# First half's expert results: a writing gather, an accumulating gather, and the residual rows added from scratch

**Profile.** How to read it: one execution, slowest core, us unless ns; L and a number is a source line. 1 busy time by engine, 2 the same in 40 slices (tenths; PEclk the granted TensorE clock), 3 DMA queues, 4 the chain that set the end, 5 groups by cost and what they waited for, 6 DMA issues and landing times.

```text
span 1115.9 us, 20343 instructions
## 1 busy us (share of the span) xinstructions
PE 1060.0 (95%) x6338; PEld 916.8 (82%) x6338; DVE 776.9 (70%) x1725; ACT 393.6 (35%) x770; POOL 424.9 (38%) x400
## 2 busy tenths in 40 slices
PE   5999999999999998996799899999999999999995
PEld 3899989999999997865578688888888888877874
DVE  5678787888787767754564777777777777763745
ACT  3546363555446464421211222222222222442300
POOL 2845453554446332045753100000011010088876
PEclk8999999999999999897999999999999999999998
DMA  9264573556367455425745436534354251265556
GB/s 265 97 213 130 165 246 120 176 140 226 129 201 189 148 180 153 144 72 185 215 150 170 156 119 222 170 127 145 106 194 159 84 194 50 79 134 86 77 89 141
DMA packets 113588, 168.61 MB, mean 151 GB/s; under 512 B 17104, under 2 KB 87376, under 8 KB 113360
## 3 DMA queue, kind: packets, MB, share of 16 engines
q1 hardware_dynamic: 93136, 120.09, 35.3%
q0 software_dynamic: 20352, 47.23, 15.5%
HBM read 96.14 MB, written 71.14 MB: 150 GB/s over the span
## 4 chain that ended last, share of the span: by engine, by line
PE 77%; POOL 7%; issue 6%; DMA 3%; another core or an unknown queue 2%; SPq 1%; DVE 1%; POOLq 0%; ACT 0%; DVEq 0%; ACTq 0%
PE wide L552 19%; PE wide L1933 18%; PE bank L552 11%; PE bank L1933 9%; PE wide L1415 4%; POOL first_half L1346 3%; PE bank L1958 3%; POOL x_second L1346 2%; PE bank L643 1%; PE bank L1926 1%; PE wide L1475 1%; PE bank L1415 1%; PE wide L1499 1%; DMA lora<-in_expert_lora 1%
## 5 line engine op out<-in xcount | busy, mean ns | idle before, releaser
L1933 PE MATMUL wide<-expert_ring,xsT 128*128 x642 | 171.9, 404 | 2.3 <-DVE xsT L2022 1.5
L1933 PEld LDWEIGHTS wide<-expert_ring,xsT 128*128 128x128 f32 x642 | 114.4, 190 | 22.8 <-issue 2.9
L1991 ACT ACTIVATE gsT<-bank 128x512 fp32r<-128x512 f32 x71 | 42.5, 599 | 243.0 <-PE bank L1958 243.0
L1816 POOL DMA_DIRECT2D expert_ring<-experts_scratch x24 | 17.2, 718 | 270.0 <-DVE slots_h L2040 192.4
L2034 DVE TENSOR_TENSOR slots_h<-wide,expert_bias 128x512 f32<-128x512 f32 x71 | 49.1, 691 | 69.2 <-PE wide L1933 68.9
L1364 POOL DMA_INDIRECT slot_rows_scratch<-ring,slot x64 | 68.3, 1067 | 56.2 <-DVE slot L1761 32.2
L535 POOL TENSOR_TENSOR folded_matrix<-fold,folded_matrix 128x512 fp32r<-128x512 f32 x48 | 64.2, 1344 | 42.6 <-ACT folded_matrix L729 39.7
L552 PE MATMUL wide<-xnT,w 128*128 128x512 f32 x234 | 60.3, 399 | 0.0
L552 PE MATMUL wide<-xnT,pT 128*128 128x512 f32 (+2 forms) x288 | 59.2, 351 | 0.0
L1933 PEld LDWEIGHTS bank<-expert_ring,gsT 128*128 128x128 f32 x432 | 56.1, 189 | 3.5 <-issue 0.3
L532 POOL TENSOR_TENSOR rsa<-vea,half 128x1 f32<-128x1 f32 x32 | 21.3, 666 | 97.6 <-DVE vea L911 96.6
(11 more groups left out here) (285 smaller groups left out, 2551.9 us busy)
## 6 DMA issues: line engine op xcount, KB each, us to landing
experts_scratch<-folded_matrix SPq DMA_DIRECT2D x24, 1024.0 KB, 5.3
expert_ring<-experts_scratch POOLq DMA_DIRECT2D x24, 1024.0 KB, 6.1
raw<-in_expert_weights SPq DMA_DIRECT2D x24, 512.0 KB, 7.5
xs_ring<-slot_rows_scratch SPq DMA_DIRECT2D x71, 128.5 KB, 2.1
slot_results_scratch<-ys_ring SPq DMA_DIRECT2D x71, 128.0 KB, 2.1
slot_rows_scratch<-zeros SPq DMA_DIRECT2D x23, 385.5 KB, 7.5
ring<-xn_scratch SPq DMA_DIRECT2D x16, 514.0 KB
xn_scratch<-u SPq DMA_DIRECT2D x16, 512.0 KB, 7.4
```

The costliest lines, as they stand in the source:

```text
L1933: ins = mm(o, parts[i], moving, start=(first and q == 0), stop=(last and q == 2))
L1991: return nc.scalar.activation(o, i, ACT.Copy)
```

**Starting point.**

| | before |
|---|---|
| median of 3 runs | 1112.42 us (1111.38 to 1112.49) |
| profiled execution, own time | 1117.55 us |
| its span | 1115.9 us |
| PE busy | 1060.0 us (95%) |
| DVE busy | 776.9 us (70%) |
| POOL (GpSimd) busy | 424.9 us (38%) |
| software DMA queue (GpSimd's) | 47.23 MB, 15.5% |
| hardware DMA queue (SyncE's) | 120.09 MB, 35.3% |

**Task.**

```python
x = x + attn0(xn) + ffn0(xn)              # layer 0
xn = layernorm(x)
scores = softmax(xn @ Wg.T)
w, idx = top_k(scores, 2); w = w / w.sum(-1)
gates = (one_hot(idx, 8) * w[..., None]).sum(1)
h1, h3 = lora_in(xn, W1, ...), lora_in(xn, W3, ...)
y = einsum('te,ted->td', gates, lora_out(silu(h1) * h3, W2, ...))
out = x + attn1(xn) + y
```

**Patch.** The load of the first half's rows into `zx` (`LZ`) is gone. The first gather of a first-half tile writes `zx` instead of accumulating into it; the second accumulates. A new GpSimd unit `ZA`, one for every four tiles, waits for their gathers and then adds the rows of `x2` to `zx` by an accumulating transfer; `SZ` waits for that transfer. The waits on the experts' buffers move from `LZ` to the first gather. In GpSimd's list `YS:13` comes behind `GZ1:15`, and `ZA:3` between `YS:13` and `YS:15`.

```diff
--- before.py
+++ after.py
@@ -1063,13 +1063,13 @@
     """,
     "gpsimd": """
         GX0:0 GX0:1 GX0:2 GZ0:0 GX1:0 GZ0:1 GX1:1 GZ0:2 GX1:2 GZ1:0 GX0:3 GX0:4 GX0:5 GX1:3 GZ0:3 GX0:6 GZ1:1
-        GZ0:4 GX1:4 GZ0:5 GX0:7 GX1:5 GX1:6 GZ1:2 GZ1:3 GX0:8 YS:1 GX1:7 GZ1:4 GX0:9 GZ0:6 GX0:10 GX1:8
-        GZ1:5 GZ0:7 GZ0:8 GX1:9 GZ1:6 GZ0:9 GZ1:7 YS:3 GX1:10 GX0:11 GX0:12 GZ1:8 GX0:13 YS:5 GZ0:10 
-        GZ1:9 GZ0:11 GX1:11 GZ0:12 GZ1:10 YS:7 GX0:14 GX1:12 GZ1:11 GX0:15 YS:9 GZ1:12 GX1:13 GX1:14 GZ0:13
-        GZ0:14 GX1:15 YS:11 GZ0:15 GZ1:13 YS:13 GZ1:14 GZ1:15 YS:15
+        GZ0:4 GX1:4 GZ0:5 GX0:7 GX1:5 GX1:6 GZ1:2 GZ1:3 GX0:8 YS:1 GX1:7 GZ1:4 GX0:9 ZA:0 GZ0:6 GX0:10 GX1:8
+        GZ1:5 GZ0:7 GZ0:8 GX1:9 GZ1:6 GZ0:9 GZ1:7 YS:3 GX1:10 GX0:11 ZA:1 GX0:12 GZ1:8 GX0:13 YS:5 GZ0:10 
+        GZ1:9 GZ0:11 GX1:11 GZ0:12 GZ1:10 YS:7 GX0:14 GX1:12 GZ1:11 GX0:15 YS:9 GZ1:12 ZA:2 GX1:13 GX1:14 GZ0:13
+        GZ0:14 GX1:15 YS:11 GZ0:15 GZ1:13 GZ1:14 GZ1:15 YS:13 ZA:3 YS:15
     """,
     "sync": """
-        LX:0 LZ:0 LZ:1 LX:1 SZ:0 SX:0 SZ:1 SX:1 SX:2 SZ:2 SZ:3 SX:3 EN:0
+        LX:0 LX:1 SZ:0 SX:0 SZ:1 SX:1 SX:2 SZ:2 SZ:3 SX:3 EN:0
     """,
 },
 )
@@ -1209,7 +1209,7 @@
 
     B0, Q0, H0, T0 = (half * NB * n for n in (1, 4, 2, TPB))
     if half:
-        z_in, z_stored = [sem(f"first_half_in{b}") for b in range(NB)], sem("first_half_stored")
+        z_in, z_stored = [sem(f"first_half_in{q}") for q in range(2 * NB)], sem("first_half_stored")
         added = {n: [sem(f"added_{n}_{t}") for t in range(4)] for n in ("z", "x")}
     else:
         chosen, slots_ready, ranks_ready = sem("experts_chosen"), sem("slots_ready"), keep["ranks_ready"]
@@ -1317,11 +1317,6 @@
                     sp.wait_ge(t_done, T_AT[("UT", TPB // 2 - 1)] + 1)
                 sp.dma_start(ring[i][:], scr["xn1"][pair].rearrange("(t p) k d -> p t (k d)", p=P)
                              ).then_inc(ring_in[i], 16)
-            elif kind == "LZ":
-                if n == 0:
-                    sp.wait_ge(*before["rows_out"])
-                    before["experts_in"](sp)
-                sp.dma_start(zx[:, n, :, :], x2_b[n]).then_inc(z_in[n], 16)
             elif kind == "EN":
                 for q4 in range(2 * NB - 1):
                     sp.wait_ge(stored[q4], 16 * (half + 1))
@@ -1329,8 +1324,7 @@
                 sp.wait_ge(z_stored, 16 * 2 * NB)
             elif kind == "SZ":
                 b, rows_of = n // 2, slice(n % 2 * 4, n % 2 * 4 + 4)
-                for t in range(4 * n, 4 * n + 4):
-                    sp.wait_ge(*all_added("z", t))
+                sp.wait_ge(z_in[n], 16)
                 sp.dma_start(out_b[b][:, rows_of, :], zx[:, b, rows_of, :]).then_inc(z_stored, 16)
 
         return unit
@@ -1343,8 +1337,12 @@
 
             if k or t >= 4:
                 pool.wait_ge(added[name][t % 4], 16 * (TOPK * (t // 4) + k))
-            nc.gpsimd.indirect_dma_start(out=target, out_offset=None, in_=scr["ys"], in_offset=index(k, tile_at),
-                                         bounds_check=SLOTS - 1, compute_op=ALU.add).then_inc(added[name][t % 4], 16)
+            if name == "z" and not k:
+                nc.gpsimd.indirect_dma_start(out=target, out_offset=None, in_=scr["ys"], in_offset=index(k, tile_at),
+                                             bounds_check=SLOTS - 1).then_inc(added[name][t % 4], 16)
+            else:
+                nc.gpsimd.indirect_dma_start(out=target, out_offset=None, in_=scr["ys"], in_offset=index(k, tile_at),
+                                             bounds_check=SLOTS - 1, compute_op=ALU.add).then_inc(added[name][t % 4], 16)
 
         chosen_first = []
 
@@ -1373,9 +1371,16 @@
             elif kind in ("GZ0", "GZ1"):
                 if n == 0:
                     before["results_stored"](pool)
-                if kind == "GZ0" and n % TPB == 0:
-                    pool.wait_ge(z_in[n // TPB], 16)
+                if kind == "GZ0" and n == 0:
+                    pool.wait_ge(*before["rows_out"])
+                    before["experts_in"](pool)
                 add_rows(zx[:, n // TPB, n % TPB, :], n, int(kind[2]), n, "z")
+            elif kind == "ZA":
+                b, rows_of = n // 2, slice(n % 2 * 4, n % 2 * 4 + 4)
+                pool.wait_ge(stored[n], 16)
+                for t in range(4 * n, 4 * n + 4):
+                    pool.wait_ge(*all_added("z", t))
+                nc.gpsimd.dma_start(zx[:, b, rows_of, :], x2_b[b][:, rows_of, :], accum_op=ALU.add).then_inc(z_in[n], 16)
             elif kind in ("GX0", "GX1"):
                 if n == 0:
                     before["results_stored"](pool)
```

**Effect.** New time over old: 1.0035, so close to no change.

| | before | after |
|---|---|---|
| median | 1112.90 us (13 runs, 1110.12 to 1114.08) | 1116.69 us (12 runs, 1113.56 to 1119.08) |
| ratio, 95% interval | | 1.0035 [1.0025, 1.0045] |
| profiled execution, own time | 1117.55 us | 1117.3 us |
| its span | 1115.9 us | 1115.6 us |

What follows compares the result with a forecast made beforehand. Prediction: GpSimd does not bound the last stage, TensorE is above 90% busy, only the tail counts. Rows ready near 1115 plus 4.6 give 1119.6, some 4 us over the 1115.9 span; forecast 1116.4 us, range 1110 to 1121.

Steps and rivals of the forecast that it cites:

- one more transfer at the end: Tail of the last stage: the fourth accumulating transfer follows the last gather's landing, making the end some 4 us later; slower 0.60.
- time saved there turns into waits: Last stage, GpSimd: what it gains before 1098.74 us is mostly lost in waits; only the tail counts.
- a way to the other side: Middle of the last stage: GpSimd's roots hold VectorE and TensorE, 4 us less work wins, end near 1109.5; faster 0.17.
- The cost of the transfers on GpSimd: GpSimd, last stage: four accumulating transfers cost back some 4 us, 0.7 us each and gaps.
- The gain of the gathers: GpSimd, last stage: sixteen gathers without accumulation save an estimated 0.5 us each, 8 us in all.
- last gather starts earlier, from the first gather: Tail: one plain gather (0.5) and the moved root (1.0) let the last gather start near 1105.5, before 1106.96.
- its start to the transfer's issue: Tail: the last gather lands 3.8 us after its start, at 1109.3; only then can the fourth transfer be issued.
- issue to landing of 512 KB, accumulating: Fourth transfer: 0.7 us issue, then 5 us, estimated from a plain megabyte's 6.1; rows ready near 1115.
- landing to the issue of the last four stores: SyncE at the tail: first half's store and last four stores issued once rows are ready, near 1115; no gap counted.
- that issue to the end: End of the span: 4.6 us after the last four stores are issued, as before, so 1115 + 4.6 = 1119.6.
- SyncE's order: Tail: SyncE works in order, so the last four stores wait behind the first half's store until near 1115.
- The late reciprocal root: Tail: root of tiles 12 and 13 some 3 us later than 1103.48, as VectorE's last work; hides under the transfer's wait.

**Why the prediction was right.**

**The main cause.** The forecast was 1116.4 us, some 4 us slower, from one more transfer at the end; measured were 1116.69 us. The kernel is 3.8 us slower (ratio 1.0035) because the first half's last four tiles now have one more transfer in series at the very end. The rows from scratch used to be loaded ahead of the gathers, some 145 us before the end. Now they are added after them: the transfer waits until the last gather has landed, and the store waits until the transfer has landed. With the last four tiles done the old way, the reciprocal root of tiles 12 and 13 in its old place and the rest of the change kept, the kernel measured 0.9995 [0.9978, 1.0012] of before, and the stretch from the first gather to the end was 140.5 us, against 145.0 with the change and 140.2 before.

**What bounds the stage.** The forecast said that GpSimd, though it gathers nearly without a pause, does not bound it, and that time saved there turns into waits. Shown: TensorE's last matmul ended 128.2 us after the first gather before, after, and with all four accumulating transfers left out. In that last kernel GpSimd waited 13.1 us for VectorE's variances in place of 4.8, and the end came only 0.6 us earlier. The forecast named a way to the other side: that GpSimd's late reciprocal roots hold TensorE up, so that 4 us less work for GpSimd would return more than the tail costs. It falls: without the transfers GpSimd had 8 us less to do, and TensorE's end did not move.

**The cost of the transfers on GpSimd** was the step that was mis-sized. The forecast took 0.7 us for the issue of each and some 4 us in all with the gaps. The records of the accumulating ones are 1.39 to 1.95 us long, 7.2 in all; each of the first three begins 0.5 us before the gather ahead has ended by its record, so that each transfer takes about 1.4 us more of GpSimd's time, twice the forecast. The gain of the gathers was about as forecast (8 us): the writing ones took 1.13 us, the accumulating ones 1.58 in the same kernel and 1.64 before, 9.1 us less over the stage in the two traces. The second half's gathers took 1.4 us more. Net, GpSimd's busy time fell from 109.6 to 107.7 us, by 1.9 us and not by 4. This did not matter, as the stage does not hang on it.

**The tail, term by term**, in us:

| term | forecast | measured |
|---|---|---|
| last gather starts earlier, from the first gather | 1.5 | 2.03 |
| its start to the transfer's issue | 3.8 | 4.73 (4.19 to its landing, 0.54 more) |
| issue to landing of 512 KB, accumulating | 0.7 + 5 | 5.9 |
| landing to the issue of the last four stores | 0 | 0.5 |
| that issue to the end | 4.6 | 4.6 |
| sum against before | +3.7, called some 4 | +4.73 in the traces, +3.8 timed |

The 11.11 us from the last gather to the last stores replace 4.33; less 2.03 for the earlier gather this is 4.75, the growth of the stretch. Four small misses went one way: the gather's flight was 0.4 us longer, the gap ahead of the transfer's issue 0.5 and one issue of SyncE 0.5 were not counted, and the transfer took 0.2 more. One went the other way: the gather started 0.5 earlier. Of its 2.03 us the root moved behind it gave 1.49 (1.0 was forecast) and the cheaper gather with the rest of the list 0.54 (0.5 was forecast), by the kernel with the root put back. The flight of 5 us behind the issue was a guess from a plain megabyte's 6.1 us that came out well. That the timed 3.8 us lies nearer to the forecast than the 4.7 of the traces is no support for its terms.

**SyncE's order.** The forecast put the last four stores behind the wait. They were ready at 1108.49 us and issued at 1111.01. With these four stores sent ahead of the first half's store, the stretch was 143.3 us: 1.7 us of the 4.7 come back, 3.1 remain. The order alone is no cause: the kernel before had it too, with the first half's last store issued at 1110.9 and the same five stores in its last 5.0 us. It costs only now, as the four are ready while the first half's rows are not.

**The late reciprocal root.** The change moved the root of tiles 12 and 13 behind the last gather, and the forecast said that its lateness hides under the transfer. The stretches bear this out both ways, though the timed intervals alone don't separate the kernels: with the transfer gone from the last four tiles the late root cost 1.6 us of the stretch; with the transfer in, putting the root back cost 1.4 us, because the last gather, on which the transfer waits, then starts 1.5 us later.

**What accumulation costs.** With the fourth transfer writing instead of adding (its tiles then hold the scratch rows alone) it landed 4.4 us after its issue instead of 5.9, and the stretch was 143.3 us. It went as 128 packets of 4 KB where the accumulating one went as 512 of 1 KB, so the 1.5 us hold the smaller packets as well as the adding. Whether this adds to what the other order of the stores gives is open, as the two were not tried together. The Trainium skill, "DMA: Bandwidth & Descriptors", section "Anatomy of one DMA", gives for a transfer from GpSimd's queue about 2.0 us plus the bytes over 436 GB/s, an estimate of 3.2 us for 512 KB. The trace does not agree: the plain transfer took 4.4 us from issue to landing, the accumulating one 5.9, in a tail where little else moved. The same page, section "Rules for kernel authors", says that an accumulating transfer reads its destination and writes it later, with nothing holding the bytes between, so that one must wait for the earlier transfer's semaphore. That is why the wait behind the gathers can't simply be dropped; no run here tried it.

**What to carry to other kernels.**

Additions commute but their waits do not: load what is known early first, and let what comes late be the last transfer ahead of the store. Before moving work off a busy-looking engine, look at what ends the stage; here an engine with 0.3 us gaps between its gathers had no say in the 128 us in which TensorE worked; only its last items, behind TensorE's end, did. An order that is right for one tail (the late root) costs in another (1.6 us with the transfer gone, by the stretch), so each change to a list of units is to be tried against the tail as it is.

**What the runs showed of the hardware.**

An accumulating transfer of 512 KB has a record of 1.39 to 1.95 us on GpSimd, a plain one of 0.88. It went as 512 packets of 1 KB, the plain one from the same engine as 128 of 4 KB. The accumulating ones in the middle of the stage, among gathers, landed up to 8.0 us after their issue, the last 5.9. A gather that writes took 1.03 us at its shortest and 1.13 on average, one that accumulates 1.54 and 1.58, of the same 128 rows of 1 KB. Moving the four stores of 128 KB ahead gave 1.7 us: behind the 512 KB store the five together moved about 1 MB at some 340 GB/s, for 3 us, as this view of the changed kernel's window 1100 to 1120 us shows (40 slices of 0.5 us). Half a megabyte less behind the wait is 1.5 us at that rate, an estimate from this view:

```profile
GB/s 363 225 127 145 100 84 129 21 0 0 0 0 0 31 102 129 178 201 201 180 27 0 0 326 346 344 344 342 340 55 0 0 0 0 0 0 0 0 0 0
```

The accumulating transfer is the stretch in the middle, 102 to 201 GB/s.
